# Third layer: two heads' scores and row maxima side by side in 64-row halves of the TensorE array

## The chip, the cores and the metric

One core of a Trainium2 chip runs the whole program in one launch. The metric is device time in microseconds from the first to the last instruction of the program; the median of several executions is compared. Inside the core the engines work side by side, each in its own instruction order: TensorE (PE, its weight loads PEld), VectorE (DVE), ScalarE (ACT), GpSimd (POOL) and SyncE (SP), which issues most DMAs. They wait for one another through semaphores.

## The reference, cut to what matters

Input `x` has 4 rows (batch) of 1024 tokens with 128 channels. Four layers follow, each with an attention-like branch and a gating branch. The third layer, the one that changes, has full attention over 1024 keys with 16 heads of 8 channels, with rotary embedding, then a switch-style expert network (8 experts, 80 slots each) as its gate:

```python
q, k, v = heads(xn @ Wq + bq), heads(xn @ Wk + bk), heads(xn @ Wv + bv)   # 16 heads of 8
q, k = apply_rope(q), apply_rope(k)
s = softmax(q @ k.T / sqrt(8)) @ v                                         # all 1024 x 1024
...
x = x + s * silu(switch_ffn(xn))
```

## The kernel before, in words

**Precision.** A product q·k of 8 channels is made on bf16 matmuls by splitting each f32 number into three bf16 parts and stacking nine part products along the contraction dimension: 9 x 8 = 72 rows (`R = 9 * DH`). `net.qs` and `net.ks` hold these stacks, one column block for each of the 4 heads of a group (`GH = 4`). Three further rows of the q stack hold the negated row maximum in three bf16 parts (`neg`), against rows of ones in the k stack (rows 64 to 96 are set to one, the parts overwrite what lies below 72), so that a score comes out of one 75-row matmul already reduced by its maximum.

**Batches, blocks.** `attention_layer` runs over batches `e` = (head group `g`, half `hf` of the queries): 4 rows x 4 groups x 2 halves = 32 batches in the third layer. A batch has 8 blocks, one for each tile of 128 keys, so there are 256 blocks. For one block the engines do this:

- *scores* (line 1205): 4 matmuls, one for each head, 128 keys x 512 queries, into one of the 3 banks of `ps_st`. Score number `u` waits until the exponential `u-3`, which read the same bank, is done: `if u >= 3: pe.wait_ge(S["exped"], u - 2)`.
- *exponentials* (line 1266): ACT reads the bank and writes `prob` (f32).
- *values* (line 1188): `values(b-1)`, for the block before, 4 heads in four 32-column groups of the array, f32, into `ps_o`.
- *maxima* (lines 1237 and 1299): for the batch that comes next, 4 matmuls (`fills`) of 128 queries x 512 keys into a ring `mx` of 4 banks, and 4 reductions by DVE.

At the end of a batch's maxima PE transposes them (line 1249), DVE splits the negated maxima into three parts (lines 1310 to 1317), and SP writes these into the q stack (line 1168, 3 DMAs); the batch's first score waits for that. The output of a batch is copied by ACT (line 1277) and transposed by PE (line 1253).

**The other work.** Into the same streams are woven the switch network (`SwitchFfn`, lines 2368 to 2406), the normalisation and projections of the next row (`TwiceNormed`, lines 627, 631, 802) and their PSUM banks, which come from the same ring `mx`. The order on each engine is fixed when the program is built: a planner gives every step a due time (`score_at`, `fill_at`, `values_at`, `turn_max_at`, and those of the networks) from cost formulas, and `weave` merges the streams by due time. A due time orders; it does not delay.

In the order of one block before the change, scores are due at 0, 0.2, 0.4 and 0.6 of the block, fills at odd eighths, and the values of the block before at 0.65. The maxima of a batch are planned to be ready `NEG = 5.0` us ahead of its scores.

**Loads.** `load_stack` brings the stacks of a head group from DRAM by 9 DMAs on SP, one group ahead. `Projection` makes the first row's parts; it keeps them in memory lent by `qs[1]` and `ks[1]`.

The fourth layer (lines 2968 to 3120) has matmuls of 64 rows and 64 columns (line 3060), which is the only place where the kernel before uses row halves.

Of the kernel before, what the change touches and what calls it, by code (L numbers as in the profile page):

```python
# [326 lines left out]

@contextmanager
def attention_memory(net, small):


    with ExitStack() as keep:
# [3 lines left out]
        net.qs = [kept(f"qs{i}", [P, 2, GH, HALF], BF16) for i in range(2)]  # L336
        net.ks = [kept(f"ks{i}", [P, GH, T], BF16) for i in range(2)]
# [16 lines left out]
def load_stack(net, sp, g, landed):  # L354


    n, h = divmod(GH * g, NH)
    for r in range(3):
        for i in range(2):
            sp.dma_start(net.qs[g % 2][24 * r:24 * r + 24, i, :, :],  # L360
                         net.q_scr[n, h:h + GH, :, :, i * HALF:(i + 1) * HALF].rearrange("h a d t -> (a d) h t")).then_inc(landed, 16)
        sp.dma_start(net.ks[g % 2][24 * r:24 * r + 24, :, :],
                     net.k_scr[n, h:h + GH, r:r + 3].rearrange("h a d t -> (a d) h t")).then_inc(landed, 16)


STACKED = 16 * (6 + 3)


class Projection:
# [4 lines left out]
             "second", "k_others", "ones1"]  # L374

    def __init__(self, net, src_ch, w, bias=None, bias_s=None, rope=False):
# [4 lines left out]
        self.part = [net.qs[1][:, :, :, :].rearrange("p i h c -> p (i h c)")[:, 0:3 * T].rearrange("p (a t) -> p a t", a=3),  # L381
                     net.ks[1][:, 0:3, :]]
# [79 lines left out]
    def gpsimd(self, pool):  # L462
        net, nc, S, part = self.net, self.net.nc, self.S, self.part
        yield -1.0
        nc.gpsimd.memset(net.ks[0][64:96, :, :].bitcast(U32), 0x3F803F80).then_inc(S["ones"], 1)
        pool.wait_ge(S["ones"], 1)
# [14 lines left out]
        nc.gpsimd.memset(net.ks[1][64:96, :, :].bitcast(U32), 0x3F803F80).then_inc(S["ones1"], 1)  # L481
        pool.wait_ge(S["ones1"], 1)
# [9 lines left out]
    def load_queries(self, queue, i):  # L492
        net, S = self.net, self.S
        cs = slice(i * HALF, (i + 1) * HALF)
        queue.wait_ge(S[("q_first", "q_second")[i]], 48)
        for r in range(3):
            queue.dma_start(net.qs[0][24 * r:24 * r + 24, i, :, :],
                            net.q_scr[0, 0:GH, :, :, cs].rearrange("h a d t -> (a d) h t")).then_inc(S[("first", "second")[i]], 16)

    def keys(self, sp, i):  # L500
# [9 lines left out]
        sp.wait_ge(S["ones"], 1)  # L510
        sp.wait_ge(stored, 16 * 5)
        for r in range(3):
            sp.dma_start(net.ks[0][24 * r:24 * r + 24, :, cs],
                         net.k_scr[0, 0:GH, r:r + 3, :, cs].rearrange("h a d t -> (a d) h t")).then_inc(S[("k_landed", "k_landed2")[i]], 16)

    def transfers(self, sp):
# [10 lines left out]
        for a in range(3):  # L527
            sp.dma_start(net.q_scr[0, GH:NH, a], part[0][others, a, :]).then_inc(S["stored"], 16)
        yield self.after
        sp.wait_ge(S["stored"], 16 * 3)  # L530
        sp.wait_ge(S["q_first"], 48)
        sp.wait_ge(S["ones1"], 1)
# [23 lines left out]
class Arrival:  # L556
# [116 lines left out]
    def scalar(self, act):  # L673
# [4 lines left out]
        for at, a, u in sorted([(self.unit_at(u) + 3.0, 0, u) for u in range(4)] + [(self.unit_at(u) + 6.0, 1, u) for u in range(4)]):  # L678
# [3 lines left out]
            if a == 0:  # L682
# [4 lines left out]
                if u == 0 and self.row >= 2:  # L687
                    act.wait_ge(self.before.S["kept"], 16 * 8)
                nc.scalar.activation(part[m][:, 0, cs], self.ta[:, u % 2, :], ACT.Copy).then_inc(S["p1"], 1)
# [253 lines left out]
NEG = 5.0  # L943
# [3 lines left out]
def attention_layer(net, mode, scale, proj, ffns, arrivals=(), departures=()):  # L947
# [9 lines left out]
    R = 9 * DH  # L957
    KR = R + 3
# [25 lines left out]
    for e, (g, hf) in enumerate(batches):  # L984
        row = []
        for t in range(4 * hf, 4 * hf + 4):
            lo, hi = keys_of(t)
            for i, k0 in enumerate(range(lo, hi, HALF)):
# [3 lines left out]
                row += [(t, k0, k1, h, n, i) for h in range(0, GH, n)]  # L992
# [37 lines left out]
    begin = [proj.land + max_time[0] + NEG]  # L1030
# [26 lines left out]
    max_begin = [proj.land] + [begin[e] - NEG for e in range(NB)]  # L1057
# [2617 lines left out]
```

## Time and profile before

| | us |
|---|---|
| median of 3 runs (lowest, highest) | 4251.13 (4243.29, 4268.44) |
| the profiled execution: its span | 4253.9 |
| of which first and second layer | about 0 to 1670 |
| third layer, set-up and first maxima | about 1670 to 1725 |
| third layer, scores and all that lies beside them | about 1725 to 2817 |
| fourth layer | about 2817 to the end |
| busy PE, DVE, ACT over the span | 3659.6, 2656.3, 2155.1 |

The busy times are of one profiled execution. A matmul's recorded duration contains its way through the array, so that matmuls overlap in the record; what one costs in a stream is the distance from its start to the next start. The column PEclk, or "granted clock", is the share of full TensorE speed that was granted, 1.00 or 0.50 at any moment.

### The profile page before, as it was taken

The page shows a single profiled execution, that of the slowest core. Times are in us where ns is not written, and L with a number is a line of the kernel's source. Part 1 is how long each engine was busy: PE and PEld are TensorE (multiplying, and loading weights), DVE is VectorE, ACT ScalarE, POOL GpSimd, SP SyncE. Part 2 cuts the span into 40 slices and gives each one's busy share as a digit, 9 for nine tenths or more (in the row PEclk, how much of TensorE's full clock was granted, in tenths as well). Part 3 has the DMA queues.
Part 4 walks back from the last instruction along what each step waited for, and adds up shares of the span by engine and source line. Part 5 has one row for each costly group of instructions (what it writes and reads, how often), then busy time and mean ns, then how long its engine had stood idle before and what let it go on. Part 6 is the DMA issues. An engine that isn't in the chain of part 4 may idle for free. (4 is left out here: it accounts for less than half of the span.)

```text
span 4253.9 us, 74287 instructions
## 1 busy us (share of the span) xinstructions
PE 3659.6 (86%) x27416; PEld 2097.3 (49%) x27416; DVE 2656.3 (62%) x5977; ACT 2155.1 (51%) x4957; POOL 861.8 (20%) x1067
## 2 busy tenths in 40 slices
PE   5988878888989996899899899988878887887887
PEld 3655654444545543333333333445555665555555
DVE  5667646565555654776766767736655665665665
ACT  3555554554555453565555655754554554444454
POOL 1111000000010002122232132124212331431421
PEclk8999988988999898899999999989998998999999
DMA  3222301111101102111011111002120230321112
GB/s 107 62 48 45 77 20 47 36 24 31 36 17 43 29 13 91 28 32 38 17 43 32 23 37 33 15 38 62 37 71 23 61 80 8 79 61 27 53 42 54
DMA packets 146011, 183.15 MB, mean 43 GB/s; under 512 B 29972, under 2 KB 99796, under 8 KB 142324
## 3 DMA queue, kind: packets, MB, share of 16 engines
q1 hardware_dynamic: 139748, 170.93, 16.0%
q10 hardware_dynamic: 5904, 7.48, 0.7%
q8 instruction: 220, 3.60, 0.3%
q14 instruction: 139, 1.14, 0.1%
HBM read 91.69 MB, written 34.08 MB: 30 GB/s over the span
## 5 line engine op out<-in xcount | busy, mean ns | idle before, releaser
L1266 ACT ACTIVATE prob<-ps_st 128x512 f32<-128x512 f32 (+3 forms) x2432 | 1120.6, 511 | 1127.9 <-PE ps_st L1208 586.4
L1299 DVE TENSOR_REDUCE mhalf<-mx 128x1 f32<-128x512 f32 (+3 forms) x2064 | 1265.7, 652 | 658.4 <-PE mx L1240 324.4
L1237 PE MATMUL mx<-ks,qs 72*128 72x512 bf16 (+3 forms) x2304 | 793.2, 373 | 130.2 <-DVE g_tok L1874 52.5
L1205 PE MATMUL ps_st<-qs,ks 75*128 75x512 bf16 (+3 forms) x2432 | 780.5, 355 | 66.3 <-ACT prob L1266 44.5
L1188 PE MATMUL ps_o<-prob,vst 128*32 128x512 f32 (+3 forms) x5376 | 580.0, 514 | 0.1
L1237 PEld LDWEIGHTS mx<-ks,qs 72*128 72x128 bf16 x2304 | 232.4, 103 | 558.3 <-DVE mhalf L1299 192.7
L1205 PEld LDWEIGHTS ps_st<-qs,ks 75*128 75x128 bf16 x2432 | 243.1, 101 | 327.7 <-ACT prob L1266 172.1
L1349 POOL COPY vst<-v_tok 128x256 f32<-128x256 f32 x48 | 19.9, 418 | 1218.4 <-PE ps_o L1188 1217.2
L3202 ACT ACTIVATE o<-ps,nm,lrq 128x128 f32<-128x128 f32 x512 | 227.0, 462 | 43.9 <-DVE nm L3317 43.7
L1188 PEld LDWEIGHTS ps_o<-prob,vst 128*32 128x32 f32 x5376 | 114.5, 111 | 178.9 <-ACT prob L1266 78.8
L2278 POOL TENSOR_SCALAR ffn_small<-bcs,table 80x128 f32<-80x128 f32 x256 | 148.9, 603 | 122.9 <-PE mx L2406 115.6
L1932 PE MATMUL mx<-stream 128*128 128x128 f32 x1024 | 157.1, 297 | 0.3 <-DVE mhalf L1299 0.2
L1932 PEld LDWEIGHTS mx<-stream 128*128 128x128 f32 x1024 | 140.3, 206 | 31.3 <-issue 21.9
L1208 PE MATMUL ps_st<-band_kq_bf,ident_bf 128*128 128x128 bf16 (+2 forms) x1024 | 151.1, 219 | 0.0
L3076 PE MATMUL pt<-table,o 128*128 128x128 f32 x512 | 87.4, 300 | 68.7 <-ACT o L3202 66.9
L1240 PE MATMUL mx<-band_qk_bf,ident_bf 128*128 128x134 bf16 (+2 forms) x960 | 135.8, 223 | 0.0
L3270 DVE SCALAR_TENSOR_TENSOR o<-ps,stream,tabs 128x512 f32<-128x512 f32 x128 | 94.5, 743 | 66.0 <-ACT ctx_tok L3172 27.4
L1905 PE MATMUL mx<-xn_ch,stream 128*128 128x512 f32 x256 | 120.8, 620 | 4.3 <-ACT stream L1891 4.3
L2989 PE MATMUL ps<-xn_ch,stream 128*128 128x512 f32 x256 | 120.9, 594 | 3.5 <-DVE xn_ch L3258 3.5
L1208 PEld LDWEIGHTS ps_st<-band_kq_bf,ident_bf 128*128 128x128 bf16 x1024 | 103.2, 101 | 26.6 <-issue 7.6
L1240 PEld LDWEIGHTS mx<-band_qk_bf,ident_bf 128*128 128x128 bf16 x960 | 97.3, 102 | 32.2 <-issue 6.9
L1208 PE MATMUL ps_st<-later_kq_bf,ident_bf 128*128 128x128 bf16 x512 | 112.6, 234 | 0.0
(476 smaller groups left out, 6394.2 us busy)
## 6 DMA issues: line engine op xcount, KB each, us to landing
qs<-q_scr SPq DMA_DIRECT2D x279, 96.0 KB
ks<-k_scr SPq DMA_DIRECT2D x135, 192.0 KB
lkt<-o SPq DMA_DIRECT2D x256, 64.0 KB, 2.0
lve<-lv SPq DMA_DIRECT2D x24, 512.0 KB, 4.5
lqt<-o SPq DMA_DIRECT2D x160, 64.0 KB, 2.0
tabs<-local_tables SPq DMA_DIRECT2D x4, 2048.0 KB, 8.0
k_scr<-part SPq DMA_DIRECT2D x30, 256.0 KB, 3.1
lqt<-o ACTq DMA_DIRECT2D x96, 64.0 KB, 2.1
```

The lines of the kernel that those rows point to most:

```text
L1188: last = nc.tensor.matmul(ps_o[32 * h:32 * h + 32, a - hf * HALF:z - hf * HALF], vst[:, g % 2, kt, h, :], prob[:, b % PROBS, h, a - q0:z - ...
L1205: last = nc.tensor.matmul(ps_st[:, u % 3, 0:q1 - q0], ks[g % 2][0:KR, h, kt * P:(kt + 1) * P], qs[g % 2][0:KR, hf, h, q0 - hf * HALF:q1 - ...
L1208: last = nc.tensor.matmul(ps_st[:, u % 3, c0:c1], net.ident_bf, m[:, a:z], start=False, stop=(j == len(masks) - 1))
L1237: last = nc.tensor.matmul(bank[:, j * w:(j + 1) * w], qs[g % 2][0:R, hf, h0 + j, (t - 4 * hf) * P:(t - 4 * hf + 1) * P], ks[g % 2][0:R, h0 ...
L1240: last = nc.tensor.matmul(bank[:, j * w + c0:j * w + c1], net.ident_bf, m[:, a:z], start=False, stop=(k == len(masks) - 1))
L1266: nc.scalar.activation(prob[:, b % PROBS, h, 0:q1 - q0], ps_st[:, u % 3, 0:q1 - q0], ACT.Exp, scale=scale).then_inc(S["exped"], 1)
L1299: nc.vector.tensor_reduce(mhalf[:, hf, h0:h0 + heads, t - 4 * hf, part], bank[:, 0:heads * (k1 - k0)].rearrange("p (n w) -> p n w", n=head ...
L1905: nc.tensor.matmul(bank, W(f"l1_w1_{e}")[:, j * P:(j + 1) * P], self.src_ch[:, c * HALF:(c + 1) * HALF], start=True, stop=True).then_inc(S ...
L1932: last = nc.tensor.matmul(bank[:, t * C:(t + 1) * C], self.h[:, i, j, t * P:(t + 1) * P], W(f"l1_w2_{e}", self.HB, j), start=(j == 0), sto ...
L2278: last = nc.gpsimd.tensor_scalar(self.sec_t[:, t % 2, e, :], self.bcs[:, t * P:(t + 1) * P], net.K("slot_id")[0:CAP, e:e + 1], None, ALU.i ...
L2989: last = nc.tensor.matmul(pab[:, n % 2, s, :], W(f"l3_wqkv{d}")[:, c0:c0 + P], ch[:, i * HALF:(i + 1) * HALF], start=True, stop=True)
L3202: nc.scalar.activation(pr[:, g, i, :], ps[:, t % 2, g, i, :], ACT.Exp, bias=nm[:, g, i:i + 1], scale=norm[t][:, i // 2, g, i % 2:i % 2 + 1 ...
```

## The change

The third layer alone gets another form of stack, `NARROW`. Seven of the nine part products (56 rows) of two heads lie side by side: heads 0 and 1 of a group in partitions 0 to 63, heads 2 and 3 in 64 to 127, with the three rows of maxima at 56 to 58 of each half. The two part products that are missing (16 rows) lie in two small stacks `kx` and `qx` at partition 32 x head.

- *Maxima* are made from the 56 rows alone, without the two small products; heads are taken as 2, 0, 3, 1, so that two successive fills lie in different halves.
- *Scores* of two heads (0 and 2, then 1 and 3) are issued together: two matmuls of 59 rows in the two halves, then two of 16 rows that add the missing products into the same two banks, each with its semaphore increment.
- *Due times*: both scores of a pair at 0 and both of the next at 0.5 of a block, pairs of fills at 0.25 and 0.75, values at 0.88; maxima are planned 7.0 us ahead (`NEG_NARROW`), the planner halves the cost of a fill and raises that of a reduction.
- *Loads*: 18 DMAs for the main stacks and 12 for the small ones in place of 9; 6 DMAs in place of 3 for the negated maxima; the first row's loads are doubled likewise. The first row's parts lie in memory of their own, and the second row's first copy waits until the first row's stores out of it are done.

```diff
+WIDE = Stack([(0, 0, 3), (0, 1, 3), (0, 2, 3)], 1, [slice(64, 96)])
+NARROW = Stack([(0, 0, 2), (0, 1, 3), (0, 2, 2)], 2, [slice(32, 64), slice(96, 128)])
...
+    def lane(self, h):
+        return 64 * (h // self.wide), h % self.wide
...
+def load_apart(net, sp, g, landed):
+    n, h0 = divmod(GH * g, NH)
+    for h in range(GH):
+        sp.dma_start(net.kx[32 * h:32 * h + 2 * DH, g % 2, :], net.k_scr[n, h0 + h, 1:3].rearrange("a d t -> (a d) t")).then_inc(landed, 16)
+        for i in range(2):
+            sp.dma_start(net.qx[32 * h + DH * i:32 * h + DH * (i + 1), g % 2, :], net.q_scr[n, h0 + h, 2]).then_inc(landed, 16)
...
-    R = 9 * DH
-    KR = R + 3
+    form = net.form
+    R = form.rows
+    paired = form.groups == 2
+    heads_in_turn = (0, 2, 1, 3) if paired else (0, 1, 2, 3)
...
-                row += [(t, k0, k1, h, n, i) for h in range(0, GH, n)]
+                row += [(t, k0, k1, h, n, i) for h in ((2, 0, 3, 1) if paired else range(0, GH, n))]
...
-        return n * ((k1 - k0) / 2400 + 0.06 * len(max_masks(t, k0, k1)))
+        return n * ((k1 - k0) / 2400 / form.groups + 0.06 * len(max_masks(t, k0, k1)))
...
-        return (f[4] * (f[2] - f[1]) + 62) / 960
+        return (f[4] * (f[2] - f[1]) + (150 if paired else 62)) / 960
...
-    def score_at(b, h):
-        return clock.at(starts[b] + 0.2 * h * lasts[b])
+    def score_at(b, n):
+        return clock.at(starts[b] + (0.5 * (n // 2) if paired else 0.2 * n) * lasts[b])
...
-        return clock.at(starts[b + 1] + 0.65 * lasts[b + 1])
+        return clock.at(starts[b + 1] + (0.88 if paired else 0.65) * lasts[b + 1])
...
+        if paired:
+            return clock.at(starts[b] + (0.5 * int(2 * (at - starts[b]) / lasts[b]) + 0.25) * lasts[b])
...
-                for a in range(3):
-                    sp.dma_start(qs[g % 2][R + a:R + a + 1, hf, :, :], neg[:, hf, a, :]).then_inc(S["neg_landed"], 16)
+                for x in range(form.groups):
+                    for a in range(3):
+                        sp.dma_start(qs[g % 2][64 * x + R + a:64 * x + R + a + 1, hf, :, :],
+                                     neg[4 * form.wide * x:4 * form.wide * (x + 1), hf, a, :]).then_inc(S["neg_landed"], 16)
...
+            def score_bank(u):
+                if u >= 3:
+                    pe.wait_ge(S["exped"], u - 2)
+                return ps_st[:, u % 3, :]
...
+                    if paired and n % 2 == 0:
+                        score(b, n, False)
+                        score(b, n + 1, False)
+                        score_apart(b, n).then_inc(S["scores"], 1)
+                        score_apart(b, n + 1).then_inc(S["scores"], 1)
...
+                        row, lane = form.lane(h0 + j)
+                        last = nc.tensor.matmul(bank[:, j * w:(j + 1) * w], qs[g % 2][row:row + R, hf, lane, (t - 4 * hf) * P:(t - 4 * hf + 1) * P],
+                                                ks[g % 2][row:row + R, lane, k0:k1], start=True, stop=not masks)
...
-        with attention_memory(net, SMALL):
+        with attention_memory(net, SMALL, NARROW):
```

## Rows read from the trace of the kernel before

**Rows 1.** The profile's page, part 1, and the 40 slices of part 2.

```profile
PE 3659.6 (86%) x27416; PEld 2097.3 (49%) x27416; DVE 2656.3 (62%) x5977; ACT 2155.1 (51%) x4957; POOL 861.8 (20%) x1067
PE   5988878888989996899899899988878887887887
PEclk8999988988999898899999999989998998999999
```

**Rows 2.** Busy time by stretch: start:end, length, engines (instructions), PEclk, DMA share, GB/s.

```profile
1725.00:2817.00 1092.00, 1003.73 (x5687) 417.45 (x5691) 768.47 (x1570) 639.79 (x1234) 275.59 (x426) 0.94 0.13 33
...
1908.00:1925.00 17.00, 17.00 (x59) 6.77 (x55) 7.38 (x15) 5.92 (x11) 0.00 (x0) 0.50 0.00 1
...
2700.00:2817.00 117.00, 110.28 (x694) 48.06 (x696) 68.83 (x131) 77.06 (x152) 37.71 (x65) 1.00 0.15 48
```

**Rows 3.** Groups by line and shape in 1725:2817: busy us, mean ns | idle before.

```profile
L1299 DVE TENSOR_REDUCE mhalf<-mx 128x1 f32<-128x512 f32 x989 | 634.5, 684 | 250.2 <-PE mx L1237 246.4 <-DVE neg L1317 1.3
L1266 ACT ACTIVATE prob<-ps_st 128x512 f32<-128x512 f32 x1023 | 552.1, 598 | 461.1 <-PE ps_st L1205 457.6
L1237 PE MATMUL mx<-ks,qs 72*128 72x512 bf16 x988 | 381.0, 402 | 41.8 <-DVE tabs L2334 17.7 <-DVE ffn_small L2318 7.6 <-DVE bcs L2323 6.1
L1205 PE MATMUL ps_st<-qs,ks 75*128 75x512 bf16 x1024 | 371.1, 400 | 36.7 <-ACT prob L1266 23.9 <-DMA qs<-neg 9.8 <-DVE mhalf L1299 2.5
```

**Rows 4.** Timeline of one block, PE and ACT: start, duration, ..., [idle before <-releaser].

```profile
1740.95 0.39 PE L1237 MATMUL mx<-ks,qs 72*128 72x512 bf16 x1
1741.18 0.38 PE L1205 MATMUL ps_st<-qs,ks 75*128 75x512 bf16 x1
...
1741.60 2.06 ACT L1266 ACTIVATE prob<-ps_st 128x512 f32<-128x512 f32 x4 [0.88 <-PE ps_st L1205]
...
1742.49 0.38 PE L1237 MATMUL mx<-ks,qs 72*128 72x512 bf16 x1
...
1742.80 1.07 PE L1188 MATMUL ps_o<-prob,vst 128*32 128x512 f32 x8
...
1743.80 0.39 PE L1237 MATMUL mx<-ks,qs 72*128 72x512 bf16 x1
```

**Rows 5.** Timeline of PE in the second layer, an 8-row matmul behind one of 128 columns.

```profile
649.75 0.22 PE L1240 MATMUL mx<-later_qk_bf,ident_bf 128*128 128x128 bf16 x1
649.90 1.50 PE L1921 MATMUL mx<-w,stream 8*128 8x128 f32 x8
```

**Rows 6.** Timeline of PE in the fourth layer, matmuls in quarters of the array.

```profile
3483.34 1.10 PE L3060 MATMUL ps<-lkt,lqt 64*64 64x128 f32 x32
```

**Rows 7.** Timeline of PE and ACT in the last batch, which has no fills beside it.

```profile
2813.10 0.82 PE L1205 MATMUL ps_st<-qs,ks 75*128 75x512 bf16 x3
2814.18 0.39 PE L1205 MATMUL ps_st<-qs,ks 75*128 75x512 bf16 x1 [0.26 <-ACT prob L1266]
2814.49 1.06 PE L1188 MATMUL ps_o<-prob,vst 128*32 128x512 f32 x8
2815.49 0.82 PE L1205 MATMUL ps_st<-qs,ks 75*128 75x512 bf16 x3
...
2813.52 2.07 ACT L1266 ACTIVATE prob<-ps_st 128x512 f32<-128x512 f32 x4 [0.33 <-PE ps_st L1205]
```

**Rows 8.** Waits in 1725:2817: who for whom, us in total, times, longest.

```profile
PEld mx L1237 <- DVE mhalf L1299: 134.9, 167, 1.7
PEld ps_st L1205 <- ACT prob L1266: 78.9, 131, 4.6
...
PEld ps_st L1205 <- DMA qs<-neg: 19.6, 19, 1.9
...
PE ps_st L1205 <- DMA qs<-neg: 9.8, 11, 1.7
```

**Rows 9.** Timeline of SP: writing the maxima's parts, then the loads of a stack.

```profile
1921.30 1.80 SPq L1168 DMA_DIRECT2D qs<-neg  x3
1925.04 0.72 SPq L360 DMA_DIRECT2D qs<-q_scr  x2
...
1928.32 0.38 SPq L362 DMA_DIRECT2D ks<-k_scr  x1
1956.93 1.78 SPq L1168 DMA_DIRECT2D qs<-neg  x3
```

**Rows 10.** Timeline of PE, a piece of the switch network inside a block.

```profile
1899.88 0.38 PE L1205 MATMUL ps_st<-qs,ks 75*128 75x512 bf16 x1
1900.09 1.95 PE L2406 MATMUL mx<-xn_ch,ffn_small 80*128 80x128 f32 x16
1901.88 0.38 PE L1205 MATMUL ps_st<-qs,ks 75*128 75x512 bf16 x1
```

More of the change, by code:

```diff
@@ L325, in _, with __init__, pieces, attention_memory @@
                             last.then_inc(S["turned"], 1)
+class Stack:
+    def __init__(self, runs, groups, ones):
+        self.runs, self.groups, self.ones = runs, groups, ones
+        self.wide = GH // groups
+        self.rows = DH * sum(n for _, _, n in runs)
+        self.apart = 9 * DH - self.rows
+        self.loads = 3 * len(runs) * groups + (3 * GH if self.apart else 0)
+    def lane(self, h):
+        return 64 * (h // self.wide), h % self.wide
+    def pieces(self, h0):
+        for e in range(self.groups):
+            row = 64 * e
+            for a, k, n in self.runs:
+                yield slice(row, row + DH * n), slice(h0 + e * self.wide, h0 + (e + 1) * self.wide), slice(a, a + n), slice(k, k + n)
+                row += DH * n
+WIDE = Stack([(0, 0, 3), (0, 1, 3), (0, 2, 3)], 1, [slice(64, 96)])
+NARROW = Stack([(0, 0, 2), (0, 1, 3), (0, 2, 2)], 2, [slice(32, 64), slice(96, 128)])
 @contextmanager
-def attention_memory(net, small):
+def attention_memory(net, small, stack=WIDE):
     with ExitStack() as keep:
@@ L380, in __init__ @@
         flat = net.prob[:, :, :, :].rearrange("p b h c -> p (b h c)")
-        self.part = [net.qs[1][:, :, :, :].rearrange("p i h c -> p (i h c)")[:, 0:3 * T].rearrange("p (a t) -> p a t", a=3),
-                     net.ks[1][:, 0:3, :]]
+        self.part = part or [net.qs[1][:, :, :, :].rearrange("p i h c -> p (i h c)")[:, 0:3 * T].rearrange("p (a t) -> p a t", a=3),
+                             net.ks[1][:, 0:3, :]]
+        self.third = len(net.form.runs) * net.form.groups
+        self.ones = len(net.form.ones)
         self.ta = flat[:, 0:2 * T].rearrange("p (u c) -> p u c", u=4)
@@ L495, in load_queries @@
         queue.wait_ge(S[("q_first", "q_second")[i]], 48)
-        for r in range(3):
-            queue.dma_start(net.qs[0][24 * r:24 * r + 24, i, :, :],
-                            net.q_scr[0, 0:GH, :, :, cs].rearrange("h a d t -> (a d) h t")).then_inc(S[("first", "second")[i]], 16)
+        for rows, heads, a, _ in net.form.pieces(0):
+            queue.dma_start(net.qs[0][rows, i, :, :],
+                            net.q_scr[0, heads, a, :, cs].rearrange("h a d t -> (a d) h t")).then_inc(S[("first", "second")[i]], 16)
     def keys(self, sp, i):
@@ L940, in steady @@
     return out
-NEG = 5.0
+NEG, NEG_NARROW = 5.0, 7.0
 RING = 4
@@ L1055, in copy_at @@
         return clock.at(starts[b + 1] + 0.95 * lasts[b + 1])
-    max_begin = [proj.land] + [begin[e] - NEG for e in range(NB)]
+    max_begin = [proj.land] + [begin[e] - lead for e in range(NB)]
     max_from = [clock.at(max_begin[e]) for e in range(NB + 1)]
@@ L1133, in stacked @@
         def stacked(g):
-            return STACKED * ((g + 1) // 2)
+            return 16 * form.loads * ((g + 1) // 2)
+        negs = 16 * 3 * form.groups
         def bank_of(*item):
@@ L1205, in scores @@
-                    last = nc.tensor.matmul(ps_st[:, u % 3, 0:q1 - q0], ks[g % 2][0:KR, h, kt * P:(kt + 1) * P],
-                                            qs[g % 2][0:KR, hf, h, q0 - hf * HALF:q1 - hf * HALF], start=True, stop=not masks)
-                    for j, (m, a, z, c0, c1) in enumerate(masks):
-                        last = nc.tensor.matmul(ps_st[:, u % 3, c0:c1], net.ident_bf, m[:, a:z], start=False, stop=(j == len(masks) - 1))
-                    last.then_inc(S["scores"], 1)
-                    if h == 3 and b >= 1:
+                        if paired:
+                            pe.wait_ge(S["apart"], 16 * 3 * GH)
@@ new lines, in scores @@
+                    if paired and n % 2 == 0:
[3 more added lines that the diff above has]
+                        score_apart(b, n + 1).then_inc(S["scores"], 1)
+                    if not paired:
+                        masks = score_masks(kt, q0, q1)
+                        last = score(b, n, not masks)
+                        for j, (m, a, z, c0, c1) in enumerate(masks):
+                            last = nc.tensor.matmul(ps_st[:, (GH * b + n) % 3, c0:c1], net.ident_bf, m[:, a:z], start=False,
+                                                    stop=(j == len(masks) - 1))
+                        last.then_inc(S["scores"], 1)
```

109 lines of the change are left out of this document (64 added, 45 removed).

## The prediction

> **What bounds the kernel now.** I read the busy shares first, then the stretch of the third layer, then its costliest lines, then one block in order of time. PE is busy 86% of the whole span, DVE 62%, ACT 51% [rows 1]; in the stretch that changes, 1092 us long, PE is busy 1004 us, DVE 768, ACT 640, at a granted clock of 0.94 [rows 2]. DVE's and ACT's largest idle is time in which they wait for PE: 246 and 458 us [rows 3]. So PE sets the pace. The block in [rows 4] shows how tightly: it has no other work in it, PE has no idle time, and from one fill at 1740.95 to the same place at 1743.80 it takes 2.85 us. Fills and scores follow each other every 0.22 us (1740.95 to 1741.18, and on), eight in a block; the values take the rest. The mean of all 256 blocks is 1092/256 = 4.27 us, so about 1.4 us of a block is other work (as in [rows 10]), stretches at half clock [rows 2] and waits.
>
> **Part 1, what is removed from PE's stream.** Four fills become two pairs. If the halves of a pair run together, two slots of 0.22 us go: 0.44 x 256 = **-113 us**. Do halves run together? In [rows 6] 32 matmuls of 64 x 64, each with 128 columns, take 1.10 us with their way out. One after the other, f32 matmuls of as many columns take (1901.88 - 1900.09)/16 = 0.112 us each [rows 10], so 32 would take 3.6 us. So all four quarters worked at once, which includes two row halves that write the same partitions of two banks. That is what the change needs. The pairs of scores bring nothing of this kind: 4 scores of 75 rows become 2 pairs of 59 rows and 2 pairs of 16 rows, four slots before and four after. **0 us.**
>
> **Part 2, what is added: changes of the array's shape.** Fill at 1742.49, values at 1742.80 is 0.31 us where 0.22 is the usual step: changing from the full array to 32-column groups costs 0.09 us [rows 4]. The same for a change in rows alone: the matmul of 128 columns at 649.75 (0.053 us at full clock) is followed by the 8-row one at 649.90, 0.15 later, so 0.097 us [rows 5]. I take 0.095 for every change. A block had two (into and out of the values). After, its order is scores (64 rows), small scores (32 rows), fills (64), scores, small, fills, values: six. Four more x 256 x 0.095 = **+97 us**. The change between 64 and 32 rows is in no row; its bounds are 0 and 0.097, and I take the upper because both measured kinds agree on it. Other work uses all rows and now sits between halves: I counted along PE's timeline 183 runs of it in 255 blocks. By the place in which one falls it adds 1 or 2 changes, 1.25 on average: 183 x 1.25 x 0.095 = **+22 us**.
>
> The page "TensorEngine Tiling (Array Packing)" of the Trainium skill, section Key Properties, says that a change of tiling mode, not of the tile alone, drains TensorE. The 0.09 and 0.097 us agree with a drain at each change; that sentence would also have 64 to 32 rows cost one, which no row here shows. Its Theoretical Speedup table gives up to twofold for 64 rows; by that alone, without drains, part 1 would stand as -113.
>
> **Part 3, what is added: the wait for a score bank.** Three banks hold scores. A pair needs two, so its second half waits for the first exponential of the pair before; before the change a score could follow three behind. The shortest distance of two pairs: second half starts; 0.22 + 0.095 later the small ones; ACT starts 0.42 us after a score's last matmul starts (1741.18 to 1741.60 [rows 4], 2813.10 to 2813.52 [rows 7]); its first exponential is 0.60 long [rows 3]; PE starts again 0.06 later (in [rows 7] the first exponential starts at 2813.52 and ends 0.60 later at 2814.12, and the score that waited for it starts at 2814.18). Sum 0.22 + 0.095 + 0.42 + 0.60 + 0.06 = 1.39 us. In the first half of a block PE has scores, change, small scores, change, fills: 3 x 0.22 + 2 x 0.095 = 0.85 us. So it stands for 0.53 us (rounded down), unless other work fills it. The second half holds the values as well (0.85 + 1.0 + 0.09 = 1.94) and is above 1.39. Counted on the timeline of PE, 193 of 255 first halves hold no other work, as those of the blocks in [rows 4, 7]: 193 x 0.53 = **+102 us**. That such a wait is real can be seen now where no fills lie between the scores: the fourth score waits 0.26 us for ACT in each block of the last batch [rows 7], and over the stretch scores waited 79 us for it on the weight-load side [rows 8].
>
> **Part 4, what gives some back.** PE has idle time of its own in the stretch, 42 and 37 us ahead of fills and scores [rows 3], much of it for a ring bank of DVE (135 us as a wait of the weight load, [rows 8]). With PE slower, part of this falls under the new wait: 0 to -79, I take **-30 us**. At half clock a slot costs twice as much; 12% of the stretch is at half clock [rows 2], so the lost slots are worth 14 us more if a change costs the same there, and nothing more if a change doubles too: **-5 us**, bounds -14 and 0.
>
> **Part 5, DMAs.** The negated maxima take 6 issues in place of 3, 0.60 us each [rows 9], so they land 1.8 us later. The lead is raised by 2.0 planned us, and planned time is shorter than real. Scores wait for these DMAs 19.6 + 9.8 us today [rows 8]. Bounds: -29 (all of it goes) and 32 x 1.8 = +58 (none is covered); I take **-10**. Behind them on SP the stack's loads grow from 9 to 30 at 0.4 us each, 3.7 to 12 us [rows 9]; the next thing on SP came at 1956.93, 32 us behind the start at 1925.04, and that cover remains. **0**, and if it were gone the 8 us would come once for each of 16 groups. In the set-up, doubled loads of the first row, 3 more issues of 0.4 in front of the first fills and again for the second half: **+2 us**. The new wait of the second row's first copy is for stores issued in the set-up, a whole row earlier: 0. The copy waits in layers one and two are of the same kind: 0.
>
> DVE reduces the same fills at the same cost, at most 4 x 0.68 = 2.7 us in a block of 3.3, ACT at most 4 x 0.60 = 2.4 [rows 3]. Neither becomes the bound. The first and second layer keep their form.
>
> **The sum.** -113 + 97 + 22 + 102 - 30 - 5 - 10 + 2 = +65 us against the execution of 4253.9, which is 2.8 above the median of 4251.1. In the median's terms 4251 + 65 = **4316 us**, 1.5% slower. Per block without other work: 2.85 becomes 1.39 + 1.94 = 3.33.
>
> **The rivals.**
> *A, the change between 64 and 32 rows is free.* Both are row groups under the same 128 columns, and no row shows this pair. Then the 97 go and half of the 22, while PE stands longer for the bank (0.66 of work against 1.29): +0.10 x 193 = +19. Sum 65 - 97 - 11 + 19 = -24: **4227 us**, faster. The point from which it decides: with about 950 us of slope per us of change, the kernel gets even when such a change costs less than 0.027 us. Against it: both kinds of change that the trace has cost the same 0.09 to 0.097.
> *B, the clock falls more often.* At 1.00 in 2700:2817 and at 0.50 in 1908:1925, where PE was busy throughout [rows 2], so it falls for what went before. The share at half clock is 2 x 0.06 of 1092 = 131 us. PE now stands 0.53 us in most blocks. If the cold share doubles, about 131/2 = 65 us come on top: **4381 us**. Against it: the fourth layer has PE at 7 to 8 tenths with a clock of 9 [rows 1].
> *C, the negated maxima arrive late* (upper bound of part 5): +68 on the sum, **4384 us**.
> *D, the halves do not run together* (the change doesn't do what it says): six slots become twelve, +1.32 x 256 = 338, less the 102 of the bank wait which then is covered: **about 4550 us**. [Rows 6] speak against it.
> *E, ring waits and the bank wait coincide fully* (lower bound of part 4, -79): **4267 us**.
>
> **Chances.** Forecast 0.50, A 0.17, B 0.11, C 0.07, D 0.03, E 0.12. The forecast's own range is 4285 to 4345. Range with 8 in 10: from A's upper part, 4235, to above B and C, 4390. A measurement of this kernel can tell about 0.5%, that is 21 us. Faster by more (below 4230): most of A, 0.13. Within: the rest of A and part of E, 0.15. Slower: 0.72.
>
> **What would show it.** In blocks without other work the distance from values to values is 3.3 us, not 2.85. Each small score starts 0.31 us behind its large one (A: 0.22), the partner 0.01 behind. Scores wait for `prob` in most blocks, 0.4 to 0.6 us, some 100 us in total. PE's idle time rises and its busy time falls; DVE's sum stays. Waits for `qs<-neg` at 30 us or less. The prediction fails if the small scores come 0.22 us after the large ones, if the fill pairs are pulled apart by ring waits, or if the granted clock of the stretch leaves 0.94 by more than 0.03.

## The result, and the profile after

The changed kernel takes 4363.3 us (median of 4, 4347.6 to 4378.0) against 4253.6 for the one before (median of 4, run beside it). The ratio is 1.027, 95% interval 1.024 to 1.031: 110 us slower. The forecast was slower by 65.

The page of the profile after (span 4373.7 us), part 1 and the clock slices; before stands in [rows 1]:

```profile
PE 3782.0 (86%) x28440; PEld 2070.8 (47%) x28440; DVE 2651.6 (61%) x5977; ACT 2159.1 (49%) x4957; POOL 861.0 (20%) x1069
PEclk9999988999899896898997997798998998999899
```

PE is 122 us busier, with 1024 more instructions (the small scores). DVE and ACT do what they did. Busy time by stretch, columns as in [rows 2], shows where:

```profile
0.00:1670.00 1670.00, 1421.81 (x11457) 834.05 (x11458) 981.92 (x2343) 842.73 (x1806) 147.15 (x144) 0.91 0.18 44
...
1725.00:2925.00 1200.00, 1126.66 (x6641) 396.10 (x6641) 765.30 (x1571) 636.27 (x1217) 274.75 (x426) 0.90 0.10 30
2925.00:4373.00 1448.00, 1203.11 (x10225) 820.43 (x10224) 870.22 (x1967) 675.69 (x1928) 407.16 (x456) 0.92 0.19 48
```

The first two layers keep their PE work, 1422 us after and 1425 before. The third layer's stretch grows from 1092 to 1200 us, and its granted clock falls from 0.94 to 0.90. From the first values to the last the growth is 117 us in this pair of profiles (table below), whose spans differ by 120: nearly the whole loss. The lines of the stretch and its waits answer to [rows 3] and [rows 8]:

```profile
L1382 DVE TENSOR_REDUCE mhalf<-mx 128x1 f32<-128x512 f32 x991 | 630.4, 684 | 295.3 <-PE mx L1320 287.0 <-DVE neg L1400 0.6
L1260 PE MATMUL ps_st<-qs,ks 59*128 59x512 bf16 x1006 | 275.4, 418 | 34.8 <-ACT prob L1349 18.2 <-DMA qs<-neg 0.9
L1320 PE MATMUL mx<-ks,qs 56*128 56x512 bf16 x990 | 227.8, 423 | 33.8 <-DVE tabs L2417 7.8 <-DVE ffn_small L2401 5.9 <-DVE xn_ch L2410 5.6
L1267 PE MATMUL ps_st<-qx,kx 16*128 16x512 bf16 x1006 | 211.1, 416 | 0.0
```

```profile
PEld ps_st L1260 <- ACT prob L1349: 217.2, 307, 3.8
...
PEld mx L1320 <- DVE mhalf L1382: 55.6, 214, 1.3
...
PE ps_st L1260 <- ACT prob L1349: 18.2, 24, 3.3
...
PEld ps_st L1260 <- DMA qs<-neg: 2.2, 2, 1.4
```

Scores wait for an exponential 235 us in all, 103 before. Fills wait for DVE 56 us on the weight-load side, 135 before. The wait for the negated maxima is 3 us on both sides together where it was 29.

One block without other work, in order of time (to be laid beside [rows 4]):

```profile
1777.20 1.07 PE L1247 MATMUL ps_o<-prob,vst 128*32 128x512 f32 x8
...
1778.20 0.39 PE L1260 MATMUL ps_st<-qs,ks 59*128 59x512 bf16 x2
...
1778.52 0.39 PE L1267 MATMUL ps_st<-qx,kx 16*128 16x512 bf16 x2
...
1778.84 0.39 PE L1320 MATMUL mx<-ks,qs 56*128 56x512 bf16 x2
...
1779.07 0.91 PE L1260 MATMUL ps_st<-qs,ks 59*128 59x512 bf16 x2
...
1779.59 0.09 PEld L1260 LDWEIGHTS ps_st<-qs,ks 59*128 59x128 bf16 x1 [0.64 <-ACT prob L1349]
1779.91 0.09 PEld L1267 LDWEIGHTS ps_st<-qx,kx 16*128 16x128 bf16 x2 [0.23 <-issue]
...
1780.23 0.39 PE L1320 MATMUL mx<-ks,qs 56*128 56x512 bf16 x2
...
1780.55 0.64 PE L1247 MATMUL ps_o<-prob,vst 128*32 128x512 f32 x4
```

Two matmuls of 512 columns together last 0.39 us, as one alone does: the halves run at once (in the trace the partners start 3 to 4 ns apart). From scores to small scores is 0.32 us, to the fills again 0.32, where two matmuls of one shape stand 0.22 apart. The third score starts at 1779.07, its partner's weights only at 1779.59: that is the wait for a bank, inside the 0.91 of a group of two, so PE looks busy while it stands. From one group of values to the next it takes 3.35 us.

For the comparison of runs below each trace is cut at the first value matmul of each block (255 blocks), and the blocks are sorted by whether other work lies inside. The column "full clock" is the most common length without other work; it belongs to blocks with four fills, called dense below. The mean columns hold all clocks.

| kernel | first to last values, us | full clock, no other work | mean, no other work | mean, with other work | us at half clock |
|---|---|---|---|---|---|
| before, two profiles | 1084.6, 1086.7 | 2.84 | 3.50 | 4.85 | 127, 130 |
| after, two profiles | 1201.5, 1182.5 | 3.35 | 3.89, 3.79 | 5.37, 5.32 | 231, 181 |

About 110 blocks have no other work and 145 have some. Their shares of the loss are 41 us and 66 us, the mean of the two pairs of profiles.

### The profile page after: what moved, and what is told of

The parts are those of the page before. It is cut to its first block and busy times, and to the rows that moved or that the text cites. A ratio compares the mean times of both kernels' runs of the same rounds, so it can differ in the third digit from the quotient of the medians.

```text
span 4373.7 us, 76779 instructions
## 1 busy us (share of the span) xinstructions
PE 3782.0 (86%) x28440; PEld 2070.8 (47%) x28440; DVE 2651.6 (61%) x5977; ACT 2159.1 (49%) x4957; POOL 861.0 (20%) x1069
## 5 line engine op out<-in xcount | busy, mean ns | idle before, releaser
L1320 PE MATMUL mx<-ks,qs 56*128 56x512 bf16 (+4 forms) x2304 | 632.9, 380 | 129.1 <-DVE g_tok L1957 52.4
L1260 PE MATMUL ps_st<-qs,ks 59*128 59x512 bf16 (+4 forms) x2432 | 687.4, 361 | 64.8 <-ACT prob L1349 39.2
L1247 PE MATMUL ps_o<-prob,vst 128*32 128x512 f32 (+3 forms) x5376 | 597.1, 528 | 0.2 <-ACT prob L1349 0.2
L1260 PEld LDWEIGHTS ps_st<-qs,ks 75*128 75x128 bf16 (+1 forms) x2432 | 206.6, 98 | 516.8 <-ACT prob L1349 312.2
L1320 PEld LDWEIGHTS mx<-ks,qs 72*128 72x128 bf16 (+1 forms) x2304 | 183.6, 99 | 414.6 <-DVE mhalf L1382 116.6
L1267 PE MATMUL ps_st<-qx,kx 16*128 16x512 bf16 x1024 | 214.6, 416 | 0.0
L1267 PEld LDWEIGHTS ps_st<-qx,kx 16*128 16x128 bf16 x1024 | 48.7, 92 | 138.9 <-issue 138.9
```

The lines of the kernel that those rows point to most:

```text
L1247: last = nc.tensor.matmul(ps_o[32 * h:32 * h + 32, a - hf * HALF:z - hf * HALF], vst[:, g % 2, kt, h, :], prob[:, b % PROBS, h, a - q0:z - ...
L1260: return nc.tensor.matmul(score_bank(GH * b + n)[:, 0:q1 - q0], ks[g % 2][row:row + R + 3, lane, kt * P:(kt + 1) * P], qs[g % 2][row:row + ...
L1267: return nc.tensor.matmul(ps_st[:, (GH * b + n) % 3, 0:q1 - q0], net.kx[rows_of, g % 2, kt * P:(kt + 1) * P], net.qx[rows_of, g % 2, q0:q1 ...
L1320: last = nc.tensor.matmul(bank[:, j * w:(j + 1) * w], qs[g % 2][row:row + R, hf, lane, (t - 4 * hf) * P:(t - 4 * hf + 1) * P], ks[g % 2][r ...
```

## The experiments

Times are medians, ratios are against the kernel before as it ran beside each, with 95% intervals. It had medians of 4247.5, 4240.7 and 4251.0 in the three groups of runs. Theory: the changes of the array's shape and the wait for a second bank cost what the prediction says. Rivals: DVE's ring of banks, DMAs, or the clock.

To part the clock from the rest, the next table has the mean length of the blocks that ran wholly at full clock, and the granted clock over the whole program, the mean of all executions. Both are needed, as the clock moves even between executions of one kernel: the 36 of the kernel before lie along a line, from 4222 us at a clock of 0.926 to 4273 at 0.913, or 3.7 us for each 0.001. Where a clock's part is called an estimate below, it is worked out with this slope.

| kernel | no other work, full clock, us | with other work, full clock, us | granted clock (executions) |
|---|---|---|---|
| before, two profiles | 3.17, 3.21 | 4.62, 4.57 | 0.920 (36) |
| after, two profiles | 3.47, 3.43 | 5.06, 5.07 | 0.912 (4) |
| equal rows | 3.19 | 4.87 | 0.926 (10) |
| before, paired order | 3.17 | 4.62 | 0.927 (7) |
| the same with extra shapes | 3.38 | 4.69 | 0.915 (6) |
| fills first | 3.23 | 5.08 | 0.910 (4) |
| four score banks | 3.32 | 5.11 | 0.906 (4) |
| no small products | 2.84 | 4.54 | 0.921 (4) |
| the same without their loads | 2.82 | 4.59 | 0.920 (4) |
| maxima alone | 3.17 | 4.40 | 0.880 (4) |
| before, pairs alone | 3.16 | 4.61 | 0.927 (5) |
| before, later values alone | 3.21 | 4.62 | 0.918 (10) |

### The four changes between 64 and 32 rows taken away

The small products use 64 rows, 48 of them holding zeros, so scores, small scores and fills have one shape.

```diff
-                rows_of = slice(32 * heads_in_turn[n], 32 * heads_in_turn[n] + form.apart)
+                h = heads_in_turn[n]
+                rows_of = slice(64 * (h // 2), 64 * (h // 2) + 64)
                 return nc.tensor.matmul(..., net.kx[rows_of, g % 2, kt * P:(kt + 1) * P],
-                                        net.qx[rows_of, g % 2, q0:q1], start=False, stop=True)
+                                        net.qx[rows_of, g % 2, h % 2, q0:q1], start=False, stop=True)
```

> The changed kernel, but the small products are taken with 64 rows instead of 16 (rows of zeros beside them), so that scores, small scores and fills have one shape of the array; the output stays the same. Theory (mode changes plus bank wait): a step between large and small scores falls from 0.32 to 0.22 us, the shortest distance of two pairs from 1.39 to 1.29, a block without other work from 3.35 to 3.05, the whole to 4275 us (0.5% over the kernel before). Rival (the slower clock, or the pairs as such, not the changes of shape): steps stay at 0.32 or the total stays above 4340.

Measured: 4256.4 us, 1.003 [1.001, 1.005], so 107 us below the changed kernel's 4363 and 19 below the 4275 that the theory had. PE's timeline of a block:

```profile
1753.21 0.39 PE L1265 MATMUL ps_st<-qs,ks 59*128 59x512 bf16 x2
1753.44 0.38 PE L1273 MATMUL ps_st<-qx,kx 64*128 64x512 bf16 x2
1753.66 0.38 PE L1326 MATMUL mx<-ks,qs 56*128 56x512 bf16 x2
1753.88 0.38 PE L1265 MATMUL ps_st<-qs,ks 59*128 59x512 bf16 x1
1754.51 0.39 PE L1265 MATMUL ps_st<-qs,ks 59*128 59x512 bf16 x1 [0.25 <-ACT prob L1355]
...
1755.26 0.64 PE L1252 MATMUL ps_o<-prob,vst 128*32 128x512 f32 x4
```

The step is 0.23 and 0.22 where it was 0.32, with the same data flow: a change of shape costs 0.1 us. The block takes 3.04 us, 0.31 less, which is three changes: the fourth lay in the first half, where the wait sets the pace and two pairs stand only one change closer (1.39 to 1.29). The partner of the third score still waits (1753.88 to 1754.51), and the waits for `prob` even rise to 305 us. Over all blocks at full clock the gain is 0.26 us without other work and 0.20 with, together 58 of the 107 us. The rest goes with the clock, which over the executions is 0.926 where it was 0.912, by estimate 53 us. In the stretch the time at half clock falls to 68 us, and the granted clock is 0.97:

```profile
1725.00:2813.00 1088.00, 984.01 (x6678) 367.25 (x6671) 750.88 (x1557) 638.78 (x1228) 275.86 (x426) 0.97 0.11 32
```

"TensorEngine Tiling (Array Packing)" of the Trainium skill, section Key Properties, has a change of tiling mode drain the engine. This pair of runs agrees for 64 and 32 rows: 0.32 us from large to small score against 0.22, so 0.1 us a change.

### Extra changes of shape in the kernel before

The next two go together. The kernel before gets the paired order of the change (scores and fills due two at a time, values later), without any halves; then that kernel gets a matmul of 8 rows and 8 columns ahead of the first and third score.

```diff
-        return clock.at(starts[b] + 0.2 * h * lasts[b])
+        return clock.at(starts[b] + (0.5 * (h // 2) if mode == "full" else 0.2 * h) * lasts[b])
...
-        return clock.at(starts[b + 1] + 0.65 * lasts[b + 1])
+        return clock.at(starts[b + 1] + (0.88 if mode == "full" else 0.65) * lasts[b + 1])
...
+        if mode == "full":
+            return clock.at(starts[b] + (0.5 * int(2 * (at - starts[b]) / lasts[b]) + 0.25) * lasts[b])
```

> The kernel before with only the due times of the pairs (scores at 0 and 0.5, fills in pairs, values at 0.88), 72 and 75 rows as before. Theory: the bank wait comes from the small scores and the changes of shape, not from the order, so the block stays at 2.84 us and the total at 4250 us, within 0.5%. Rival (the order in pairs itself costs, by waits for banks of scores or of the ring): 4290 us or more.

Measured: 4209.5 us, 0.990 [0.986, 0.994]: 1% faster than before, which I had not expected. The block without other work is unchanged at 2.84. Time at half clock falls from 127 to 85 us:

```profile
1735.00:2791.00 1056.00, 985.53 (x5674) 407.78 (x5674) 748.16 (x1562) 625.91 (x1229) 274.97 (x426) 0.96 0.13 33
```

At full clock the blocks take what they took before (3.17 and 4.62 us, table above), so no gain of the order shows there; by the executions' clock, 0.927 against 0.920, 26 of the 38 us are the clock, an estimate. The waits are redistributed: scores now wait 202 us for `prob`, fills 50 for DVE. So 99 us of growth in the waits for `prob` come with the order alone and do not make the kernel slower.

```diff
+                    if mode == "full" and h % 2 == 0:
+                        nc.tensor.matmul(ps_st[:, u % 3, 0:8], ks[g % 2][0:DH, h, kt * P:(kt + 1) * P],
+                                         qs[g % 2][0:DH, hf, h, q0 - hf * HALF:q0 - hf * HALF + 8], start=True, stop=True)
```

> The kernel before in the order of pairs (as e4_before_paired_order) with one tiny matmul of 8 rows and 8 columns ahead of the first and the third score of each block; its result is overwritten. It adds four changes of shape to a block and nearly no columns, with one half of the loads, waits and row halves of the changed kernel. Theory (a change costs 0.1 us whatever surrounds it, and changes bring the clock down): block without other work from 2.84 to about 3.3 us, total 4209 + 4 x 0.105 x 256 + small matmuls = 4330 to 4350 us, and the time at half clock in the third layer rises from 85 to 150 us or more. Rival (the clock fell in the changed kernel by chance or by its waits): the total rises by 105 to 120 us only, the time at half clock stays near 85 us.

Measured: 4312.7 us, 1.017 [1.013, 1.022], 17 below the theory's 4330 to 4350. It is 103 us above the kernel with the paired order alone (each against the before that ran beside it: 72 over, 38 under, so 110).

```profile
1753.06 0.17 PE L1207 MATMUL ps_st<-qs,ks 8*128 8x8 bf16 x1
1753.16 0.61 PE L1210 MATMUL ps_st<-qs,ks 75*128 75x512 bf16 x2
1753.61 0.60 PE L1242 MATMUL mx<-ks,qs 72*128 72x512 bf16 x2
1754.14 0.17 PE L1207 MATMUL ps_st<-qs,ks 8*128 8x8 bf16 x1
1754.24 0.60 PE L1210 MATMUL ps_st<-qs,ks 75*128 75x512 bf16 x2
```

The last fill before the second tiny one starts 0.22 after 1753.61, at 1753.83, and the tiny one at 1754.14: 0.31 for a slot of 0.22. The block grows by 0.31 to 3.15: three changes, since one of the four lies beside the values, whose change was there already; 0.10 us each, with the tiny matmuls' own time in it. Matmuls of almost no work cost this kernel some 2.5%. Time at half clock rises from 85 to 154 us with them, and the clock of all executions falls from 0.927 to 0.915, by estimate 43 of the 103 us.

### The fills ahead of the second half

Both fill pairs fall due together in the first half of a block, to cover the bank wait.

```diff
-            return clock.at(starts[b] + (0.5 * int(2 * (at - starts[b]) / lasts[b]) + 0.25) * lasts[b])
+            return clock.at(starts[b] + 0.25 * lasts[b])
```

> The changed kernel with both pairs of fills due in the first half of a block, where PE stands for a score bank. Theory: the four fills cover 0.22 us of the 0.53 us wait and two changes of shape stay; the block without other work goes from 3.35 to 3.03 us, the total to about 4300 us. Rival (the ring of four banks pulls fills apart, or DVE is the bound): the second pair of fills waits for DVE and the total stays at 4340 to 4380.

Measured: 4370.5 us, 1.030 [1.027, 1.032]; no gain over the changed kernel.

```profile
1757.46 0.39 PE L1260 MATMUL ps_st<-qs,ks 59*128 59x512 bf16 x2
1757.79 0.39 PE L1267 MATMUL ps_st<-qx,kx 16*128 16x512 bf16 x2
1758.11 0.60 PE L1320 MATMUL mx<-ks,qs 56*128 56x512 bf16 x4
1758.55 0.69 PE L1260 MATMUL ps_st<-qs,ks 59*128 59x512 bf16 x2
```

In dense blocks it did what it should: with four fills in a row the gap before the second pair shrinks and the block takes 3.03 us. But blocks with other work went from 5.37 and 5.32 to 5.54. Four fills at once need all four banks of DVE's ring, and fills wait longer for DVE:

```profile
PEld mx L1320 <- DVE mhalf L1382: 86.8, 167, 2.6
...
PE mx L1320 <- DVE mhalf L1382: 33.2, 88, 2.3
```

120 us in place of 57. The total is the rival's. That the ring alone made it is not shown: at full clock blocks with other work take 5.08 us as they did (5.06, 5.07), and all of them together spend more time at half clock, 138 us against 115 and 97. The bank wait is real and can be covered in dense blocks, which did not shorten the program.

### Four score banks

The scores get a fourth bank, and the ring shared with DVE keeps three.

```diff
-        ps_st = net.psum("ps_st", [P, 3, HALF])
+        SB, ring_n = (4, 3) if paired else (3, RING)
+        ps_st = net.psum("ps_st", [P, SB, HALF])
...
-        mx = net.psum("mx", [P, RING, HALF])
+        mx = net.psum("mx", [P, ring_n, HALF])
```

> The changed kernel with four banks for scores and three in the ring (in place of three and four). Theory (the bank wait is its second cost): the stand of 0.53 us in front of the second pair goes, the block without other work falls from 3.35 to 2.83 us, the total to 4270 to 4300 us. Rival (the ring of three now stops the fills): scores wait no longer for ACT but fills wait for DVE instead, the total stays at 4330 us or above.

Measured: 4391.8 us, 1.036 [1.032, 1.040]. Both waits moved:

```profile
PEld mx L1323 <- DVE mhalf L1385: 105.2, 265, 1.5
PEld ps_st L1261 <- ACT prob L1352: 96.4, 128, 1.7
...
PE mx L1323 <- DVE mhalf L1385: 29.3, 75, 1.2
```

217 became 96 for the scores' weight loads, 57 became 135 for the fills. Dense blocks take 3.13 us in place of 3.35, where the theory had 2.83. The stand has moved from the second pair of scores to the second pair of fills, whose halves now start 0.31 us apart:

```profile
1774.92 0.38 PE L1261 MATMUL ps_st<-qs,ks 59*128 59x512 bf16 x2
1775.23 0.39 PE L1268 MATMUL ps_st<-qx,kx 16*128 16x512 bf16 x2
1775.55 0.70 PE L1323 MATMUL mx<-ks,qs 56*128 56x512 bf16 x2
1776.18 0.64 PE L1248 MATMUL ps_o<-prob,vst 128*32 128x512 f32 x4
```

The total is the rival's, and eight banks did not hold pairs on both sides without a stand. But the waits together fell by some 60 us and the time rose by 28. The difference lies in blocks with other work, 5.69 us in place of 5.37 and 5.32: at full clock they take 5.11, hardly more than before the fourth bank, and their time at half clock is 187 us where it was 115 and 97. So the clock has the larger part, by estimate 23 us from 0.912 to 0.906 over the executions. "TensorEngine Tiling (Array Packing)" of the Trainium skill, section Gotcha 1: PSUM Pressure, warns that row tiles write to different banks. No run here puts two halves into one bank; what the runs show is the price of needing two free ones at once.

### Without the small products, and without their loads

Both kernels leave two of the nine part products out of the scores; the second drops their loads as well.

```diff
                     if paired and n % 2 == 0:
-                        score(b, n, False)
-                        score(b, n + 1, False)
-                        score_apart(b, n).then_inc(S["scores"], 1)
-                        score_apart(b, n + 1).then_inc(S["scores"], 1)
+                        score(b, n, True).then_inc(S["scores"], 1)
+                        score(b, n + 1, True).then_inc(S["scores"], 1)
```

> The changed kernel without the small products (two of the nine part products of each score are left out; their loads stay). Theory: two slots and four changes of shape of a block go, the distance of two pairs falls to 1.08, the block without other work from 3.35 to 2.62 us, the total to about 4185 us, below the kernel before. Rival (the pairing of maxima and scores itself loses, or the doubled DMAs do): the total stays above 4260 us.

> As e3_no_small (two of nine part products left out), and without the loads and memory of the small stacks: 18 DMAs for a stack in place of 30. Theory (the DMAs are covered): 4190 us as e3, within 10. Rival (the longer queue on SP costs): 4150 us or less.

Measured: 4190.2 us, 0.986 [0.983, 0.989], block 2.61; and 4197.5 us, 0.988 [0.986, 0.991], block 2.61. The 12 added loads of a group are covered: dropping them brings nothing. The theory had 4185 and 4190. Halves of 64 rows do pay once the scores and fills have one shape, if two part products may be left out: the small products and their changes of shape cost 4363 - 4190 = 173 us, more than the pairs of fills and scores gain.

### The two profiles again

> The kernel before once more, for the same: 127 us at half clock in the first profile, 90 to 160 expected.

> The changed kernel once more, for how far the time at half clock in the third layer repeats: 231 us of 1200 in the first profile. If the fall of the clock belongs to the change it is above 180 us again; if it was chance it may be near the 127 us of the kernel before.

Measured: 4240.9 and 4349.0 us, one execution each, without an interval. Lengths are in the table above. Time at half clock repeats for before (127, 130) and varies for after (231, 181), at a granted clock of 0.92 over the same window:

```profile
1725.00:2925.00 1200.00, 1118.29 (x6720) 398.42 (x6719) 762.76 (x1586) 648.11 (x1237) 280.89 (x430) 0.92 0.10 29
```

### Halves for the maxima alone

Scores as before, in the paired order; only the row maxima use halves, 24 rows each at rows 0 and 96 (12 loads of a stack in place of 9). The maxima leave out six of the nine part products (the scores keep all).

```diff
+                        m = slice(96 * ((h0 + j) % 2), 96 * ((h0 + j) % 2) + 24) if len(net.at) == 4 else slice(0, R)
-                        last = nc.tensor.matmul(bank[...], qs[g % 2][0:R, hf, h0 + j, ...],
-                                                ks[g % 2][0:R, h0 + j, k0:k1], start=True, stop=not masks)
+                        last = nc.tensor.matmul(bank[...], qs[g % 2][m, hf, h0 + j, ...],
+                                                ks[g % 2][m, h0 + j, k0:k1], start=True, stop=not masks)
```

> One part of the change alone: scores as before (75 rows, one head at a time, order of e4_before_paired_order), but the maxima of two heads side by side, from 24 rows (three of the nine part products; the maxima leave out the other six) in rows 0 and 96. Theory: two slots of 0.22 us go, three or four changes of shape at 0.1 come, so a block without other work is 2.7 to 2.84 us and the total 4195 to 4230 us, against 4209 of its own base: the twofold use of the array is eaten by the changes. Rival (pairing pays where the scores stay whole): 4150 us or less.

Measured: 4364.5 us, 1.027 [1.024, 1.030]. Both theories missed. At full clock a block with four fills and no other work takes 2.72 us most often, shorter than 2.84 (blocks with six fills take 3.62). Over all full-clock blocks those without other work take 3.17 us as before and those with it 4.40 in place of 4.62. But the stretch is at half clock for much of its time:

```profile
1722.00:2917.00 1195.00, 1137.67 (x5673) 409.19 (x5665) 753.19 (x1560) 629.05 (x1227) 276.01 (x426) 0.80 0.14 34
```

PE has work for 95% of the stretch and is granted 0.80, with 481 us at half clock. Over the executions the clock is 0.880 against 0.919 for those of the kernel before beside it, by estimate 145 us: it takes the gain and 114 us more. Why the clock falls this far is not shown.

### The two parts of the paired order

Pairs without the later values, and later values without pairs.

```diff
-        return clock.at(starts[b + 1] + 0.65 * lasts[b + 1])
+        return clock.at(starts[b + 1] + (0.88 if mode == "full" else 0.65) * lasts[b + 1])
```

> The kernel before with values due at 0.88 in place of 0.65 and nothing else. If the later values bring the gain: 4210 us; if the pairs do: 4245 us.

> The kernel before with scores and fills due in pairs, values still at 0.65. Which half of the order brought the 1% of e4_before_paired_order: if the pairs, 4210 us here; if the later values, 4245 us here. Fills and scores alternate no more; a run of fills fills the ring at once.

Measured: later values alone (the line shown) 4256.4 us, 1.001 [0.999, 1.003]; pairs alone (the other lines of the paired order) 4209.3 us, 0.990 [0.988, 0.993]. The pairs bring the whole 1%. With the full paired order (4209.5) this is the fastest kernel here that computes everything: the due times of scores and fills in twos, nothing else. Its waits (112 for `prob`, 165 for DVE) are no smaller than before's (103 and 135), so they do not explain it. The clock does for the larger part: at full clock the blocks take 3.16 and 4.61 us, as before, time at half clock is 92 us, not 127, and the clock of the executions is 0.927 against 0.919, by estimate 28 of the 42 us. Why the pairs raise the clock stays open.

## Why the prediction was right in direction and 45 us short

**Right.** The block without other work was to take 3.33 us and took 3.35. Each part of that number held: the halves run at once (part 1, so rival D falls); a change between 64 and 32 rows costs as much as the others, 0.1 us against the 0.095 taken (part 2; rival A falls, by the timeline and by the run with equal rows); the partner of the third score waits 0.5 us for a bank (part 3). The same arithmetic gives the other kernels' blocks too. Equal rows: one change less between pairs, 1.39 - 0.095, and 0.66 + 1.0 + 0.09, together 3.05; measured 3.04. No small products: 1.39 - 0.22 - 0.095 and 0.44 + 1.0 + 0.09, together 2.61; measured 2.61.

**Part 3 held.** In the changed kernel 172 of the first halves hold no other work (193 were taken), and in them the fourth score starts 0.55 us behind the third on average (0.53 taken): 95 us, and 97 in the second profile, with 3 more in the other halves, where +102 was taken. The sum of all waits for `prob` rose by 132 us, but the paired order alone has 99 of these and is faster than before, so the sum of a wait is not its price.

**Part 4 failed as a size.** It took -30 for waits of the ring that the new one would swallow and -5 for half clock, and part 5 added -10. The waits of fills for DVE did fall, by 79 us on the weight-load side. But the gain did not arrive: PE's own idle ahead of fills and scores was 78 us before [rows 3] and is 69 after. Rival E (full absorption, 4267) is refuted. The miss lies in the blocks with other work. Without other work, 110 blocks were to lose 0.47 us each, 52 us, and lost 41. All others together were to lose 65 - 2 - 52 = 11 us and lost 66. Without the three credits the prediction's own terms give 11 + 45 = 56 us for them. So the costs were there in about the size taken, and the step that was off is the credit of 45 us, which does not show in the total.

**The clock was left out, and part of rival B is true.** The prediction gave a departure of 0.03 from 0.94 as its limit; it was 0.04 in one profile and 0.02 in the other. At half clock a dense block takes 5.39 us before (three blocks) and 5.31 after, so an us there loses 1 - 2.84/5.39 = 0.47 and 1 - 3.35/5.31 = 0.37 us. That is 128 x 0.47 = 60 us lost before and 206 x 0.37 = 76 after: +16 us (+25 with the first profile alone), where B had +65 and the sum had -5. Two other ways bound it. At full clock the blocks without other work are 0.26 us longer and those with it 0.47, together 97 of the 107 us, which leaves 10. By the executions' clock, 0.920 and 0.912, it is 30, an estimate. So the clock has 10 to 30 us of the loss, and the larger part was lost at full clock.

**The base moved.** The change also brings the paired order, which the prediction costed only through the waits. By itself it is worth -40 us (0.990), by estimate 26 to 28 of them by the clock. Against a kernel with that order the rest of the change costs 154 us: 107 go with the changes between 64 and 32 rows, about half of them through the clock, and 47 stay with equal rows, where the bank wait outweighs the two slots saved (3.04 us a dense block against 2.84). So 65 was short by 45 although one term had been missed on the favourable side, and its closeness is in part luck: the term missed there (-40) and the credits that did not come (-45) pull in opposite directions.

**DMAs, part 5.** Right in sign, small in size. The six issues for the negated maxima take 4.1 us, the loads behind them 12.6 us, and the next thing on SP comes 23 us later:

```profile
1944.04 4.10 SPq L1226 DMA_DIRECT2D qs<-neg  x6
1951.15 0.78 SPq L394 DMA_DIRECT2D qs<-q_scr  x2
...
1963.13 0.65 SPq L406 DMA_DIRECT2D qx<-q_scr  x2
1986.48 4.02 SPq L1226 DMA_DIRECT2D qs<-neg  x6
```

The raised lead covers it: waits for `qs<-neg` went from 29 to 3 us, -26 where -10 was taken, though none of it can be told apart in the total. Rival C falls. The kernel without the 12 loads of the small stacks confirms the 0 for those; no run goes without the 9 that the main stacks add.

## What to carry to other kernels

Before a contraction is split so that heads fit side by side, count the changes of array shape in the steady block: at 0.1 us each, four of them eat two slots of 512 columns, and a remainder product padded with zero rows to its neighbours' shape was 107 us cheaper than a narrow one, about half of it through the clock. A pair needs two free banks at once; take the shortest distance of two pairs (matmul, exponential, restart) against PE's work between them, and see which ring the missing bank would have to come from. Try the new order without the new arithmetic as a run of its own, as it may be the only part that gains. And compare kernels at equal clock too, by blocks that ran wholly at full clock and by the granted clock of every execution: here one kernel's executions differ by 50 us along with their clock, and two orders that differ by 1% in time do not differ in their full-clock blocks.

## What the runs showed of the hardware

- A change between matmuls of 64 and 32 rows costs 0.1 us at full clock (0.32 us in place of 0.22), like 128 to 32 columns (0.09) and full rows to 8 rows (0.097 and 0.10). A tiny matmul of another shape between two alike costs two changes: the dense block with two of them, one beside the values, grew by 0.31 us.
- Two row halves that write the same partitions of two banks start 3 to 4 ns apart; 512 columns in each last as long as in one.
- The granted clock of the stretch differed with the matmuls in it. All with 56 or more rows and few changes: 0.93 to 0.97 (before, paired order and its two parts, equal rows, no small products), 68 to 136 us at half clock. With extra changes only: 0.93, 154 us. With 16-row pairs: 0.90 to 0.92, 181 to 242 us. With 24-row pairs: 0.80, 481 us. Long waits did not go with a low clock: the run with equal rows waits longest for `prob` (305 us) and has the highest clock. Whether few rows or the changes beside them lower it was not separated: each run with few rows also had the changes. The run with tiny matmuls says that changes go with some of it (0.915 against 0.927 over the executions), and 481 against 206 us at nearly as many changes (five in a block, six in the changed kernel) says that they are not all.
- The time of one kernel moves with its granted clock: 3.7 us for each 0.001 over 36 executions between 0.913 and 0.926.
